# Moving normalisations to ACT, folding the last scale into the weights, and splitting the feed-forward's second products over two PSUM banks

## The chip, the cores and the metric

The kernel runs on one core of a Trainium2 chip. The metric is the device time of one execution in microseconds (us). Engines are named as in the profile: PE (TensorE, the matrix products), PEld (its weight loads), DVE (VectorE), ACT (ScalarE), POOL (GpSimd) and SP (SyncE, which issues most transfers).

## What is computed

The input x has shape 8 x 1024 x 128. It is layer-normalised, goes through two layers of retention and feed-forward, is normalised again and added to x; then a product with sign weights follows on the normalised sum, and is added once more. Cut to what matters:

```python
def attn(x):                       # x: 8 x 1024 x 128, the normalised input
    for i in range(2):
        p = layer_norm(x, ln1_g[i], ln1_b[i]) @ proj_w[i] + proj_b[i]
        q, k, v, xo = split(p, 4)  # 16 heads of 8
        scores = einsum('bhld,bhmd->bhlm', q, k) * decay
        ret = einsum('bhlm,bhmd->bhld', scores, v) * silu(xo)
        x = x + ret @ reto_w[i] + reto_b[i]
        h = layer_norm(x, ln2_g[i], ln2_b[i])
        x = x + gelu(h @ ffn1_w[i] + ffn1_b[i]) @ ffn2_w[i] + ffn2_b[i]
    return layer_norm(x, lnf_g, lnf_b)

def last(x):
    w = where(weights >= 0, 1, -1)
    return clip((x @ w.T) * scale + bias, -100, 100)

x = x + attn(layernorm(x))
return x + last(layernorm(x))
```

The decay makes the scores causal over the whole length of 1024; the kernel computes them in chunks and carries a state from one chunk to the next.

## The kernel before, in words

The eight sequences are split into two streams of four. A step takes 128 positions of all sequences; a tile is 128 positions x 128 features of one sequence, so that a stream has four tiles (TILES) in a buffer of 128 x 512. There are eight steps. Each step has four turns: stream 0 layer 0, stream 1 layer 0, stream 0 layer 1, stream 1 layer 1 (class Turn, lines 53 to 98: c is the turn in the step, i the step).

The work is a software pipeline written out by hand. One phase, `play(s, ...)`, does the retention of turn r = s + 1 and the feed-forward of turn f = s. So each engine has one `play`, and the order of its statements is the order of that engine's queue; semaphores (`wait_ge`, `then_inc`) tie the engines together. `run` (line 238) calls the phases c = 0 to 3 of each step. Some phases carry work at the end of a step besides: `fin` is the final layer norm of a stream that has gone through both layers, `lst` the normalisation before the sign product, `tail` that product and the output. In the steady state c=1 and c=3 have `fin` and `tail`, c=0 and c=2 have `lst`. In c=3 and c=0 the retention is of layer 0; in c=2 and c=3 the next turn begins from the input (layer 0), in c=0 and c=1 from the buffer X of the stream whose feed-forward has just been computed.

PE in a phase (lines 457 to 504): projections of r, transposes, the sign product (`tail`), transposes of Z2, the first feed-forward products into the banks F[0] and F[1] in turn (`ffn1`, lines 295 to 299), two of the four scores between them (line 415), the second feed-forward products of all four tiles into bank F2 (`ffn2`, line 457), two more scores, retention of four tiles (lines 437 to 446, the last of them into F[0]), the transposes of Z1 for the next turn (line 303), the output projection (line 467) and the first projection of the next turn.

ACT (lines 607 to 633): biases of the projections, tanh, one of four spreads of k, four GELUs (line 601, `gelu(0)` to `gelu(3)`), 16 copies that spread v (line 586), then the high part of the transposed Z1 (line 535).

DVE (lines 893 to 959): residual addition and second norm, keys (`kx`), `YS` = product x scale (line 867), the differences `z_l`, sums of states (`half_state`, line 807), gates; for layer 0 `input_normalise`, which writes X (line 704); `final_norm` or `last_norm`; masks of two tiles (`S`, line 825); `add_feed_forward` (line 767), which adds all four tiles in one instruction; the statistics of the next turn (`first_norm`); two more masks; `first_normalise` (Z1, line 698, with line 673 as the instruction) and the gated retention.

POOL (lines 1051 to 1075): the powers -0.5 that turn variances into inverse deviations (line 1001), the additions of biases (line 997), the state, and for `tail` the output: `YB` = YS + bias, a small instruction `held`, the clip `YC`, and `OUT`. SP loads a later step's input when X of both streams (`x0_ok`) and `XRB` have been made from the present one.

Of the kernel before, what the change touches and what calls it, by code (L numbers as in the profile page):

```python
# [100 lines left out]
def retention_ffn(nc, x, columns, rows, consts, proj_w, reto_w, ffn1_w, ffn2_w, sign_w, out):  # L101
# [3 lines left out]
    with ExitStack() as ctx:  # L105
# [6 lines left out]
        def sem(name):  # L112
# [18 lines left out]
        ws_ge = sb("ws_ge", [P, WIDTH])  # L131
        ws = sb("ws", [P, WIDTH])
# [14 lines left out]
        vv1, rs1 = sb("vv1", [P, 2, TILES]), sb("rs1", [P, 2, TILES])  # L147
# [5 lines left out]
        Y3, YG, YS, YB, YC = (sb(n, [P, TILES, WIDTH]) for n in ("Y3", "YG", "YS", "YB", "YC"))  # L153
# [31 lines left out]
        rs0_ok = sem("rs0_ok")  # L185
# [16 lines left out]
        signed, ys_ok, yb_ok, yc_ok, out_ok, xrb_ok = (  # L202
            sem(n) for n in ("signed", "ys_ok", "yb_ok", "yc_ok", "out_ok", "xrb_ok"))
# [6 lines left out]
        PREP_W, PREP_B, PREP_ALL = 1, 3, 10  # L210
# [68 lines left out]
        def _(pe):  # L279
# [49 lines left out]
            def play(s, has_r, has_f, fin, lst, tail):  # L329
# [10 lines left out]
                def z2_transposes():  # L340
                    pe.wait_ge(z2_ok, f.count(2, 1))
                    if f.past():
                        pe.wait_ge(res2, f.count(1, 0))
# [4 lines left out]
                def ffn1(parts):  # L348

                    w = [slice(n * P, (n + 1) * P) for n in range(HC)]  # L350
                    for n in parts:
                        if n == 0:
# [4 lines left out]
                            if tail is not None:  # L357
                                pe.wait_ge(ys_ok, tail.group(1, 1))
# [29 lines left out]
                def z4_transposes():  # L388

                    pe.wait_ge(z4_ok, tail.group(1, 1))  # L390
                    if not has_f:
                        pe.wait_ge(ys_ok, tail.group(1, 0))
                    transposes(F[1], Z4).then_inc(z4_tt, 1)
# [28 lines left out]
                def retention(t):  # L422
# [9 lines left out]
                    pe.wait_ge(masked, r.count(TILES, t + 1))  # L432

# [99 lines left out]
        def _(act):  # L533
            def high_part(dst, src):
                return nc.scalar.activation(dst, src, ACT.Copy)  # L535

            def z1_high(r):
# [17 lines left out]
            def play(s, has_r, has_f, fin, lst, tail):  # L555
# [41 lines left out]
                def gelu(n):  # L597
                    act.wait_ge(ffn1_done, f.count(HC, n + 1))
                    if n == 0 and f.past():
                        act.wait_ge(ffn2_done, f.count(1, 0))  # L600
# [37 lines left out]
            act.dma_start(w2[:, :, :, :], ffn2_w.rearrange("l (c p) n -> p l c n", p=P)).then_inc(params, 16)  # L638
            z1_high(Turn(0, 0))
# [7 lines left out]
        def _(dve):  # L647
# [32 lines left out]

            def first_norm(r):

                st = r.stream
                if r.layer == 0:
                    dve.wait_ge(x_in[st], r.step(16, 16))
                    statistics(xin[st], st1, mv1, ln1, lambda k: r.count(4, k))
                    shifted(vv1[:, X0_PART, :], mv1)
# [4 lines left out]
                else:  # L692
                    dve.wait_ge(res2, r.count(1, -1))
                    statistics(X[st], st1, mv1, ln1, lambda k: r.count(4, k))
                    shifted(vv1[:, 0, :], mv1).then_inc(ln1, 1)

            def first_normalise(r):
                dve.wait_ge(rs1_ok, r.count(1, 1))
                if r.past():
                    dve.wait_ge(z1_t, r.count(1, 0))  # L700
                src = X[r.stream] if r.layer else xin[r.stream]
                normalise(Z1, src, mv1, rs1[:, 0, :]).then_inc(z1_ok, 1)

            def input_normalise(r):

                if r.layer == 0:
                    dve.wait_ge(rs0_ok, r.group(1, 1))
                    normalise(X[r.stream], xin[r.stream], mv1, rs1[:, X0_PART, :]).then_inc(x0_ok, 1)
# [18 lines left out]
            def play(s, has_r, has_f, fin, lst, tail):  # L727
# [35 lines left out]
                def add_feed_forward():  # L763
                    dve.wait_ge(ffn2_done, f.count(1, 1))
                    dve.wait_ge(xb2, f.count(1, 1))
# [383 lines left out]
```

## Time and profile before

| | |
|---|---|
| three runs | 815.22, 818.81, 819.49 us; median 818.81 |
| profiled execution | 819.8 us, of which 818.0 are the span from the first to the last instruction |
| PE, PEld | 742.6 us busy (91%), 622.9 (76%) |
| DVE | 682.7 us (83%) |
| ACT, POOL | 423.0 us (52%), 345.8 us (42%) |

The busy shares say which engine has most to do, not what a stage waits for. A phase of the steady state is read from one start of the output projection to the next; the list of waits then says which engine was idle and what ended the idle time, and the timelines of a phase say in which order the instructions of the others came. The number in brackets at the end of a timeline row is the idle time of that engine before the row, with the instruction that ended it.

### The profile page before, as it was taken

What the parts mean: (1) busy time and instruction counts of PE and PEld (TensorE: products, weight loads), DVE (VectorE), ACT (ScalarE), POOL (GpSimd) and SP (SyncE); (2) the same over time, 40 slices, a digit from 0 to 9 for tenths busy, and PEclk for the clock granted to TensorE, in tenths of its full rate; (3) what the DMA queues carried; (4) which work ended last, traced back from release to release, by engine and by line L of the source; (5) the groups of instructions that cost most, each with busy time, mean ns of one, the idle gap of its engine ahead of it and who ended that gap; (6) DMA issues with size and microseconds to landing.
All of it is one profiled execution on the core that took longest, in us unless ns stands there. A gap on an engine that the chain in (4) does not pass through costs nothing.

```text
span 818.0 us, 34704 instructions
## 1 busy us (share of the span) xinstructions
PE 742.6 (91%) x15040; PEld 622.9 (76%) x15040; DVE 682.7 (83%) x2197; ACT 423.0 (52%) x946; POOL 345.8 (42%) x356
## 2 busy tenths in 40 slices
PE   4899999999989998999989999899989999999973
PEld 3777887878877787877778778777878777778752
DVE  6676699897989889797987989988798888979746
ACT  2366654545565554566445466445546655455610
POOL 6221235353635435353552634445262444526241
PEclk9699999999999999999999999999999999999985
DMA  4000000010000000000000000000000000000000
GB/s 159 3 28 3 2 4 3 3 29 3 28 3 3 28 4 28 3 2 29 27 4 3 29 3 28 4 2 28 3 29 3 2 28 2 29 3 16 2 15 26
DMA packets 19479, 13.34 MB, mean 16 GB/s; under 512 B 768, under 2 KB 18560, under 8 KB 19328
## 3 DMA queue, kind: packets, MB, share of 16 engines
q1 hardware_dynamic: 17600, 9.54, 3.8%
q8 instruction: 119, 1.95, 1.0%
q10 hardware_dynamic: 1728, 1.59, 0.6%
q14 instruction: 32, 0.26, 0.1%
HBM read 6.93 MB, written 4.19 MB: 14 GB/s over the span
## 4 chain that ended last, share of the span: by engine, by line
PE 58%; DVE 28%; issue 7%; ACT 4%; POOL 2%; DMA 1%; DVEq 0%; ACTq 0%; POOLq 0%
PE R L415 13%; PE F L457 12%; DVE Z L673 8%; PE RET L446 4%; PE F L295 4%; ACT z_h L535 3%; DVE st L651 3%; DVE kx L791 3%; PE RET L437 3%; PE F L303 3%; PE R L299 3%; DVE S L825 3%; PE F L296 3%; PE F L299 3%; PE R L303 2%
## 5 line engine op out<-in xcount | busy, mean ns | idle before, releaser
L1001 POOL TENSOR_TENSOR rs<-vv,power 128x4 f32<-128x4 f32 (+1 forms) x144 | 124.9, 892 | 403.7 <-DVE vv L679 338.7
L415 PEld LDWEIGHTS R<-q_in,kx 32*128 32x128 f32 x4096 | 126.7, 191 | 37.7 <-issue 31.9
L586 ACT COPY vx<-vt 32x128 f32<-32x128 f32 x512 | 150.6, 294 | 8.6 <-DVE hbias L724 3.0
L535 ACT ACTIVATE z_h<-F 128x512 fp32r<-128x512 f32 x64 | 38.0, 594 | 215.8 <-PE F L303 215.8
L415 PE MATMUL R<-q_in,kx 32*128 32x64 f32 (+1 forms) x4096 | 136.7, 276 | 10.6 <-DVE half_state L807 8.6
L825 DVE TENSOR_TENSOR S<-R,con 128x768 f32<-128x768 f32 x128 | 116.5, 951 | 30.4 <-PE R L415 29.5
L457 PE MATMUL F<-w,hid 128*128 128x128 f32 x1024 | 122.8, 278 | 0.8 <-ACT hid L601 0.8
L457 PEld LDWEIGHTS F<-w,hid 128*128 128x128 f32 x1024 | 116.7, 192 | 2.7 <-ACT hid L601 1.5
L601 ACT ACTIVATE hid<-F,f1bias 128x512 f32<-128x512 f32 x128 | 84.6, 686 | 51.2 <-PE F L299 50.9
L997 POOL TENSOR_TENSOR X<-X,row 128x512 f32<-128x512 f32 x64 | 82.2, 1284 | 23.9 <-DVE Z L673 23.9
L303 PE MATMUL F<-con,Z 128*128 128x128 f32 x320 | 51.5, 284 | 27.4 <-DVE Z L673 26.6
L673 DVE TENSOR_SCALAR Z<-X,mv,rs 128x128 f32<-128x128 f32 x192 | 67.8, 413 | 4.9 <-POOL rs L1001 0.5
L295 PE MATMUL F<-z_h,w_h 128*128 128x512 f32 x128 | 58.4, 456 | 14.0 <-ACT z_h L535 13.2
L791 DVE TENSOR_SCALAR kx<-k_in,con 128x512 f32<-128x512 f32 x96 | 66.9, 698 | 1.1 <-ACT k_in L552 1.1
L712 DVE TENSOR_TENSOR z_l<-F,z_h 128x512 fp32r<-128x512 f32 x64 | 44.0, 688 | 28.2 <-ACT z_h L535 28.2
L303 PEld LDWEIGHTS F<-con,Z 128*128 128x128 f32 x320 | 37.9, 143 | 37.0 <-DVE Z L673 29.5
L295 PE MATMUL R<-z_h,wp_h 128*128 128x512 f32 x128 | 57.6, 450 | 0.8 <-DVE pbias L977 0.8
L446 PE MATMUL RET<-S,vx 128*32 128x64 f32 (+1 forms) x3072 | 56.4, 212 | 1.8 <-issue 1.5
L299 PE MATMUL R<-z_l,wp_h 128*128 128x512 f32 x128 | 54.5, 426 | 1.6
L446 PEld LDWEIGHTS RET<-S,vx 128*32 128x32 f32 x3072 | 44.5, 111 | 12.1 <-issue 3.4
L296 PE MATMUL R<-z_h,wp_l 128*128 128x512 f32 x128 | 51.6, 403 | 0.0
L296 PE MATMUL F<-z_h,w_l 128*128 128x512 f32 x128 | 51.4, 402 | 0.0
(110 smaller groups left out, 1382.5 us busy)
## 6 DMA issues: line engine op xcount, KB each, us to landing
xin<-x_dram SPq DMA_DIRECT2D x16, 256.0 KB, 3.3
out_dram<-OUT SPq DMA_DIRECT2D x16, 256.0 KB, 2.4
w<-ffn_w_dram ACTq DMA_DIRECT2D x2, 512.0 KB, 7.1
wp<-proj_w_dram ACTq DMA_DIRECT2D x1, 512.0 KB, 4.8
row<-rows_dram SPq DMA_DIRECT2D x1, 512.0 KB, 9.0
con<-consts_dram SPq DMA_DIRECT2D x1, 418.0 KB, 5.2
wo_in<-reto_w_dram SPq DMA_DIRECT2D x1, 128.0 KB, 6.1
ws_in<-sign_w_dram SPq DMA_DIRECT2D x1, 64.0 KB, 6.5
```

Of the source, the lines that this page charges most:

```text
L295: nc.tensor.matmul(dst, w_h, z_h, start=True, stop=False)
L296: nc.tensor.matmul(dst, w_l, z_h, start=False, stop=False)
L299: return nc.tensor.matmul(dst, w_h, z_l, start=False, stop=True)
L303: last = nc.tensor.transpose(dst[:, t * P:(t + 1) * P], src[:, t, :], ident)
L415: mm = nc.tensor.matmul(R[g][:, at:at + w], kx[quad(g), t * CHUNKS + c, :, :], q_in[quad(g), t, c * CHUNK:c * CHUNK + w], start=True, stop ...
L446: mm = nc.tensor.matmul(dst[g * CHUNK:(g + 1) * CHUNK, t * P + c * CHUNK:t * P + c * CHUNK + w], vx[:, t, c, g, :], S[t][:, g, at:at + w], ...
L457: mm = nc.tensor.matmul(F2[:, t * P:(t + 1) * P], hid[:, c, t, :], w2[:, fly, c, :], start=(c == 0), stop=(c == HC - 1), skip_group_check= ...
L586: ins = nc.scalar.copy(vx[j * CHUNK:(j + 1) * CHUNK, :, c, :, j * DH:(j + 1) * DH], v[:, :, :, j, :])
L673: ins = nc.vector.tensor_scalar(dst[:, t, :], src[:, t, :], mv[:, t, 0:1], rs[:, t:t + 1], ALU.subtract, ALU.mult)
L791: ins = nc.vector.tensor_scalar(kx[:, :, j, :], k, con[:, C_JM + j:C_JM + j + 1], None, ALU.mult)
L825: nc.vector.tensor_tensor(S[t][:, :, :].rearrange("p g (h n) -> p g h n", h=HALVES), RB[:, :, at:at + S_TILE].rearrange("p g (h n) -> p g ...
L1001: nc.gpsimd.tensor_tensor(dst, src, power[:, 0:dst.shape[1]], ALU.pow).then_inc(done, 1)
```

## The change

Three things are put together.

1. The normalisations of Z1 (for the projections) and of X from the input go from DVE to ACT, as `Identity(scale * x + bias)` with scale = the inverse deviation and bias = -mean x inverse deviation, one instruction for each tile. DVE makes -mean (`opposite`), POOL multiplies it with the root (`shift`). On ACT the input's normalisation is put between the second and the third GELU, that of Z1 after the copies of v.
2. The sign weights are multiplied by the scale once, at the start (`ws`). Then DVE adds the bias straight to the product (`last_bias`, in the place of `scale_last`), and the addition `YB` on POOL (on DVE in the last phases) goes.
3. The second feed-forward products of tiles 0 and 1 go into F[0], those of tiles 2 and 3 into F2 as before; each pair signals, and DVE adds each pair by itself. Where the next turn is of layer 1 (c=0, c=1), the statistics are made by pairs among these additions. Where it begins from the input (c=2, c=3), its statistics come before the additions.

The core of the diff, in the order PE (`retention`, `ffn2`), ACT (to `first_normalise(r.after(1))`), DVE (to `last_bias`), POOL:

```diff
+                    if t == TILES - 1 and has_f:
+                        pe.wait_ge(res2, f.count(2, 1))
...
+                    dst = (F[0], F2)[t // PAIR]
                     for c in range(HC):
-                        mm = nc.tensor.matmul(F2[:, t * P:(t + 1) * P], hid[:, c, t, :], w2[:, fly, c, :],
+                        mm = nc.tensor.matmul(dst[:, t * P:(t + 1) * P], hid[:, c, t, :], w2[:, fly, c, :],
                                               start=(c == 0), stop=(c == HC - 1), skip_group_check=True)
-                    if t == TILES - 1:
+                    if t % PAIR == PAIR - 1:
                         mm.then_inc(ffn2_done, 1)
...
+            def scaled(dst, src, part):
+                for t in range(TILES):
+                    ins = nc.scalar.activation(dst[:, t, :], src[:, t, :], IDENTITY,
+                                               bias=nm1[:, part, t:t + 1], scale=rs1[:, part, t:t + 1])
+                return ins
+
+            def first_normalise(r):
+                act.wait_ge(nm1_ok, r.count(1, 1))
+                if r.past():
+                    act.wait_ge(z1_t, r.count(1, 0))
+                scaled(Z1, X[r.stream] if r.layer else xin[r.stream], 0).then_inc(z1_ok, 1)
+
+            def input_normalise(r):
+                if r.layer == 0:
+                    act.wait_ge(nm0_ok, r.group(1, 1))
+                    scaled(X[r.stream], xin[r.stream], X0_PART).then_inc(x0_ok, 1)
...
                 if has_f:
-                    for n in range(HC):
-                        gelu(n)
+                    gelu(0)
+                    gelu(1)
+                if has_r:
+                    input_normalise(r)
+                if has_f:
+                    gelu(2)
+                    gelu(3)
...
                     if not r.final:
+                        first_normalise(r.after(1))
                         z1_high(r.after(1))
...
+            def opposite(dst, mv):
+                nc.vector.tensor_scalar(dst[:, :], mv[:, :, 0], -1.0, None, ALU.mult)
...
+                def add_feed_forward(h):
+                    dve.wait_ge(ffn2_done, f.count(2, h + 1))
+                    if h == 0:
+                        dve.wait_ge(xb2, f.count(1, 1))
                     dst = XO if f.layer == LAYERS - 1 else X
-                    nc.vector.tensor_tensor(dst[fst][:, :, :], by_tile(F2[:, :]), X[fst][:, :, :],
-                                            ALU.add).then_inc(res2, 1)
+                    pair = slice(h * PAIR, (h + 1) * PAIR)
+                    nc.vector.tensor_tensor(dst[fst][:, pair, :], by_tile((F[0], F2)[h][:, :])[:, pair, :],
+                                            X[fst][:, pair, :], ALU.add).then_inc(res2, 1)
+
+                def add_and_first_norm(r):
+
+                    add_feed_forward(0)
+                    dve.wait_ge(nm1_ok, r.count(1, 0))
+                    dve.wait_ge(res2, f.count(2, 1))
+                    sums(X[fst], st1, 0).then_inc(ln1, 1)
+                    add_feed_forward(1)
+                    dve.wait_ge(ln1, r.count(4, 1))
+                    mean_and_variance(mv1, st1, 0)
+                    dve.wait_ge(res2, f.count(2, 2))
+                    sums(X[fst], st1, 1).then_inc(ln1, 1)
+                    dve.wait_ge(ln1, r.count(4, 2))
+                    mean_and_variance(mv1, st1, 1).then_inc(ln1, 1)
+                    dve.wait_ge(ln1, r.count(4, 3))
+                    opposite(minus1, mv1)
+                    shifted(vv1[:, 0, :], mv1).then_inc(ln1, 1)
...
-                if has_f:
-                    add_feed_forward()
-                if has_r:
-                    if not r.final:
+                from_input = has_r and not r.final and r.after(1).layer == 0
+                if from_input:
+                    first_norm(r.after(1))
+                if has_f and has_r and not r.final and not from_input:
+                    add_and_first_norm(r.after(1))
+                elif has_f:
+                    add_feed_forward(0)
+                    add_feed_forward(1)
+                if has_r:
+                    if not has_f and not r.final and not from_input:
                         first_norm(r.after(1))
                     mask(2)
                     mask(3)
-                    if not r.final:
-                        first_normalise(r.after(1))
                     apply_gates()
...
+                def last_bias():
+                    dve.wait_ge(signed, tail.group(1, 1))
+                    if tail.past_groups():
+                        dve.wait_ge(yc_ok, tail.group(1, 0))
+                    nc.vector.tensor_tensor(YB[:, :, :], by_tile(F[1][:, :]), over_tiles(row[:, ROW_BI, :]),
+                                            ALU.add).then_inc(yb_ok, 1)
...
+            def shift(part, ready, value, done):
+                pool.wait_ge(ready, value)
+                nc.gpsimd.tensor_tensor(nm1[:, part, :], minus1[:, :], rs1[:, part, :], ALU.mult).then_inc(done, 1)
+
             def first_root(r):
+                if r.past():
+                    pool.wait_ge(z1_ok, r.count(1, 0))
                 inverse_root(rs1[:, 0, :], vv1[:, 0, :], ln1, r.count(4, 4), rs1_ok)
+                shift(0, rs1_ok, r.count(1, 1), nm1_ok)
                 if r.layer == 0:
+                    if r.past_groups():
+                        pool.wait_ge(x0_ok, r.group(1, 0))
                     inverse_root(rs1[:, X0_PART, :], vv1[:, X0_PART, :], ln1, r.count(4, 4), rs0_ok)
+                    shift(X0_PART, rs0_ok, r.group(1, 1), nm0_ok)
...
                 def output():
-                    pool.wait_ge(ys_ok, tail.group(1, 1))
-                    add_row(YB, YS, ROW_BI).then_inc(yb_ok, 1)
                     pool.wait_ge(yb_ok, tail.group(1, 1))
```

Left out are the declarations, the same two lines of `output` on DVE, `input_normalise(r)` taken out of DVE's play, the same statistics with `opposite` in `first_norm`, the three lines that make `ws`, and the waits whose counts become two for each turn.

## Rows read from the trace of the kernel before

**Rows 1.** The page: busy time of PE, and its clock in 40 slices.
```profile
PE 742.6 (91%) x15040; PEld 622.9 (76%) x15040; DVE 682.7 (83%) x2197; ACT 423.0 (52%) x946; POOL 345.8 (42%) x356
...
PEclk9699999999999999999999999999999999999985
```

**Rows 2.** The page: the chain that ended last, by engine.
```profile
PE 58%; DVE 28%; issue 7%; ACT 4%; POOL 2%; DMA 1%; DVEq 0%; ACTq 0%; POOLq 0%
```

**Rows 3.** Stretches (phases c=3, c=0, c=1): us, five engines' busy times, PEclk, DMA.
```profile
491.71:517.82 26.11, 23.09 (x478) 19.61 (x477) 24.92 (x75) 13.37 (x30) 15.04 (x15) 1.00 0.08 23
517.82:540.29 22.47, 22.03 (x466) 18.36 (x465) 18.66 (x66) 12.87 (x29) 6.52 (x7) 1.00 0.01 3
540.29:565.27 24.98, 23.27 (x478) 19.75 (x477) 22.80 (x70) 13.37 (x30) 14.02 (x14) 1.00 0.05 13
```

**Rows 4.** Waits of PE, 100 to 770 us: total, times, longest.
```profile
PE F L303 <- DVE Z L673: 13.8, 15, 1.9
...
PE R L415 <- DVE half_state L807: 8.6, 13, 0.7
```

**Rows 5.** Timeline of PE, 498 to 541 us (start, us, instructions, idle before).
```profile
502.30 1.09 PE L415 MATMUL R<-q_in,kx 32*128 32x64 f32 x32 [0.66 <-DVE half_state L807]
...
517.33 0.65 PE L303 MATMUL F<-con,Z 128*128 128x128 f32 x4 [1.85 <-DVE Z L673]
...
530.02 3.84 PE L457 MATMUL F<-w,hid 128*128 128x128 f32 x32
```

**Rows 6.** Timeline of DVE in phase c=3, 490 to 518 us.
```profile
500.56 1.29 DVE L791 TENSOR_SCALAR kx<-k_in,con 128x512 f32<-128x512 f32 x1
...
512.52 1.81 DVE L825 TENSOR_TENSOR S<-R,con 128x768 f32<-128x768 f32 x2
514.25 3.03 DVE L673 TENSOR_SCALAR Z<-xin,mv,rs 128x128 f32<-128x128 f32 x4
```

**Rows 7.** Timeline of POOL in phase c=3, 490 to 520 us.
```profile
500.27 1.29 POOL L997 TENSOR_TENSOR YB<-YS,row 128x512 f32<-128x512 f32 x1
501.64 0.26 POOL L1005 TENSOR_TENSOR held<-power 128x1 f32<-128x1 f32 x1
501.86 0.61 POOL L1045 TENSOR_SCALAR YC<-YB 128x512 f32<-128x512 f32 x1
...
512.68 2.00 POOL L1001 TENSOR_TENSOR rs<-vv,power 128x4 f32<-128x4 f32 x2 [0.18 <-DVE vv L690]
```

**Rows 8.** Groups of ACT instructions by form: busy us, mean ns, idle before.
```profile
L586 ACT COPY vx<-vt 32x128 f32<-32x128 f32 x512 | 150.6, 294 | 8.6 <-DVE hbias L724 3.0
...
L535 ACT ACTIVATE z_h<-F 128x512 fp32r<-128x512 f32 x64 | 38.0, 594 | 215.8 <-PE F L303 215.8
...
L568 ACT ACTIVATE kx<-k_in,con 128x512 f32<-128x512 f32 x32 | 23.4, 731 | 0.0
...
L552 ACT ACTIVATE q_in<-R,pbias 128x512 f32<-128x512 f32 x32 | 22.1, 690 | 45.6 <-PE R L299 45.6
```

**Rows 9.** Timeline of ACT: the GELUs of phase c=3, then of c=0.
```profile
504.32 1.38 ACT L601 ACTIVATE hid<-F,f1bias 128x512 f32<-128x512 f32 x2 [1.62 <-PE F L299]
...
526.25 1.27 ACT L601 ACTIVATE hid<-F,f1bias 128x512 f32<-128x512 f32 x2 [0.33 <-PE F L299]
528.40 1.39 ACT L601 ACTIVATE hid<-F,f1bias 128x512 f32<-128x512 f32 x2 [0.89 <-PE F L299]
```

**Rows 10.** Stretches of an earlier step, columns as in rows 3.
```profile
417.60:419.40 1.80, 0.00 (x0) 0.00 (x0) 1.80 (x3) 0.00 (x0) 1.67 (x2) 1.00 0.00 0
...
420.50:423.50 3.00, 3.00 (x11) 2.52 (x11) 2.66 (x14) 0.84 (x2) 0.15 (x1) 0.50 0.02 5
```

**Rows 11.** Timeline of the start: DVE's first normalisations, PE's first projection.
```profile
8.47 4.17 DVE L673 TENSOR_SCALAR Z<-xin,mv,rs 128x128 f32<-128x128 f32 x4 [1.20 <-POOL rs L1001]
...
14.59 0.77 PE L295 MATMUL R<-z_h,wp_h 128*128 128x512 f32 x1 [0.78 <-DVE pbias L977]
```

**Rows 12.** Timeline of DVE at the end, the last chain.
```profile
813.34 0.69 DVE L871 TENSOR_TENSOR YB<-YS,row 128x512 f32<-128x512 f32 x1
```

More of the change, by code:

```diff
@@ L131, in retention_ffn @@
         ws_ge = sb("ws_ge", [P, WIDTH])
+        ws_pm = sb("ws_pm", [P, WIDTH])
         ws = sb("ws", [P, WIDTH])
@@ L146, in retention_ffn @@
         X0_PART = 1
-        vv1, rs1 = sb("vv1", [P, 2, TILES]), sb("rs1", [P, 2, TILES])
+        vv1, rs1, nm1 = (sb(n, [P, 2, TILES]) for n in ("vv1", "rs1", "nm1"))
+        minus1 = sb("minus1", [P, TILES])
         vv2, vv3, vv4, rs2, rs3, rs4 = (sb(n, [P, TILES]) for n in ("vv2", "vv3", "vv4", "rs2", "rs3", "rs4"))
@@ L152, in retention_ffn @@
         z4_t = sb("z4_t", [P, GROUP])
-        Y3, YG, YS, YB, YC = (sb(n, [P, TILES, WIDTH]) for n in ("Y3", "YG", "YS", "YB", "YC"))
+        Y3, YG, YB, YC = (sb(n, [P, TILES, WIDTH]) for n in ("Y3", "YG", "YB", "YC"))
         U3 = [sb(f"U3{s}", [P, TILES, WIDTH]) for s in range(STREAMS)]
@@ L201, in retention_ffn @@
             sem(n) for n in ("ln3", "y3_ok", "yg_ok", "u3_ok", "ln4", "z4_ok", "z4_tt", "z4_tok"))
-        signed, ys_ok, yb_ok, yc_ok, out_ok, xrb_ok = (
-            sem(n) for n in ("signed", "ys_ok", "yb_ok", "yc_ok", "out_ok", "xrb_ok"))
+        signed, yb_ok, yc_ok, out_ok, xrb_ok = (
+            sem(n) for n in ("signed", "yb_ok", "yc_ok", "out_ok", "xrb_ok"))
         ident = con[:, C_ID:C_ID + P]
@@ L207, in retention_ffn @@
         PARAMS_IN = 16 * 5
-        PREP_W, PREP_B, PREP_ALL = 1, 3, 10
+        PREP_W, PREP_B, PREP_ALL = 1, 3, 11
         PREP_POOL = 2 * 3
@@ L342, in z2_transposes @@
                     if f.past():
-                        pe.wait_ge(res2, f.count(1, 0))
+                        pe.wait_ge(res2, f.count(2, 0))
                     transposes(F2, Z2, range(PAIR))
@@ L357, in ffn1 @@
                             if tail is not None:
-                                pe.wait_ge(ys_ok, tail.group(1, 1))
+                                pe.wait_ge(yb_ok, tail.group(1, 1))
                         if n >= 2:
@@ L638, in _ @@
             act.dma_start(w2[:, :, :, :], ffn2_w.rearrange("l (c p) n -> p l c n", p=P)).then_inc(params, 16)
+            first_normalise(Turn(0, 0))
             z1_high(Turn(0, 0))
@@ L692, in first_norm @@
                 else:
-                    dve.wait_ge(res2, r.count(1, -1))
+                    dve.wait_ge(res2, r.count(2, -2))
                     statistics(X[st], st1, mv1, ln1, lambda k: r.count(4, k))
+                    opposite(minus1, mv1)
                     shifted(vv1[:, 0, :], mv1).then_inc(ln1, 1)
[L697 to L708, printed above, removed]
             def low_part(r, dst, src, high, sem_h, sem_l):
@@ L901, in play @@
                     if tail is not None:
-                        scale_last()
+                        last_bias()
                     if lst is not None:
@@ L919, in play @@
                 if tail is not None:
-                    scale_last()
+                    last_bias()
                 if has_r and has_f:
@@ L987, in _ @@
             dve.wait_ge(prep, 5)
-            nc.vector.tensor_scalar(ws[:, :], ws_ge[:, :], -1.0, None, ALU.add).then_inc(prep, 1)
+            nc.vector.tensor_scalar(ws_pm[:, :], ws_ge[:, :], -1.0, None, ALU.add).then_inc(prep, 1)
+            dve.wait_ge(prep, 6)
+            nc.vector.tensor_tensor(ws[:, :], ws_pm[:, :], row[:, ROW_SC, :], ALU.mult).then_inc(prep, 1)
             split_weights(w1, COL_G2, w1_g, w1_h, w1_l, 2)
```

23 lines of the change are left out of this document (9 added, 14 removed).

## The prediction

> **What bounds the kernel now.** I read the shares of the engines first, then the chain of waits, then the list of who waited for whom, then one steady step of four phases engine by engine. PE is busy 91% of the span [rows 1] and has most of the chain, DVE the next share [rows 2]. A step shows what lies between: with nothing extra a phase takes 22.47 us [rows 3]. The two phases that also finish the previous step (c=3 and c=1; they add four transposes and the sign product, whose cost on PE stays) take 26.11 and 24.98 us. So PE sets the pace where nothing else is late, and what can be won is the time in which it waits. From 100 to 770 us two such waits are large: 13.8 us in 15 cases on the normalised tile Z, and 8.6 us in 13 cases on half_state [rows 4].
>
> Both are seen in phase c=3. At its end PE stands idle 1.85 us before the transposes of Z1 [rows 5], because DVE takes 3.03 us over the four normalisations after its masks [rows 6]. POOL works at the same time, and DVE operations that read SBUF wait for a POOL instruction to end. The third kx shows it: it starts at 500.56, POOL's YB runs from 500.27 to 501.56, and kx ends at 501.85 [rows 6, 7]. half_state stands behind that kx, and PE idles 0.66 us before the first scores [rows 5].
>
> By the Trainium skill's page SBUF — State Buffer, section Who interferes with whom, the one that issues first holds the shared pair of ports for its whole instruction. The rows agree; the page does not say who comes first when both are ready at once.
>
> **The change, part by part.** The sum is made against the profiled execution, 819.8 us (a span of 818.0), which is 1.0 above the median of 818.81.
>
> Normalisation of Z1 on ACT, all 32 turns. It leaves DVE's queue, and POOL's work no longer stretches it. What do four 128x128 activations with two pointer operands cost? No row has one. The nearest is the 32x128 copy, 294 ns with no pointer; a bias pointer adds 690 less 594, 96 ns [rows 8], so one takes 294 plus 192, 486 ns. Two GELUs in a row take 1.27 us [rows 9], against 0.69 each by the other activation with a bias [rows 8], so neighbours overlap by about 0.11. Four take 0.486 + 3 x 0.38 = 1.63 us. Bounds: 4 x 0.294 = 1.18 from the bare copy, 4 x 0.731 = 2.92 from the 512-column one with a scale pointer [rows 8].
>
> Ahead of it POOL now makes -mean x root. Bounds: the 128x1 multiplication, 0.26 us, and half of the two roots in 2.00 us, 1.00 [rows 7]. I take 0.3, since it is the operation of the first. DVE's new sign change of four means is one small instruction; even at those 0.26 us it changes no order, and I leave it inside the statistics (bounds 0 and 0.3).
>
> Does Z1 then come before PE? In c=3 the statistics are ready no later than POOL's root starts, 512.68 [rows 7]; root 1.0, shift 0.3, ACT 1.63: 515.6, and PE wanted it at 517.33 - 1.85 = 515.48 [rows 5]. That is 0.1 late. ACT has finished its copies to vx by then. What is late next is the masks: the second two start at 512.52 [rows 6] and still stand behind the addition and the statistics, so they come at about the same time, and PE's last retention waits for nothing new. In c=1 the statistics end sooner by half an addition and half the sums, which covers the shift. So 13.8 falls by 13.8 - 7 x 0.1 = 13.1 us. Bounds: if the shift costs 1.0, each of the 14 ends of c=3 and c=1 is up to 0.7 later, and 4.0 are left; at best 13.8.
>
> X0 on ACT, between the second and the third GELU, eight times in c=0 and seven in c=3. ACT's queue is in order, and behind the four stand two GELUs, then the second products on PE. In c=0 the second GELU ends at 527.52, the third began at 528.40, the last ended at 529.79 [rows 9], and PE took the products up at 530.02 [rows 5]: a hole of 0.88 and a slack of 0.23. Four in 1.63 make PE wait 1.63 - 1.11 = 0.52 us, times 8: **+4.2 us**; by the bounds +0.6 to +14.5. In c=3 the hole is 1.62 [rows 9], with the same slack 1.85, so nothing is lost, but only 0.22 of an earlier start can be used. SP's next input loads wait for X0, but also for XRB, which POOL makes a phase later, so no transfer moves; POOL's addition to X waits for X0 too, and stands behind POOL's roots at the phase's end.
>
> The scale folded into the sign weights takes one POOL addition of 1.29 us [rows 7] out of each finishing phase; DVE's instruction at that place stays (bias for scale). kx and POOL's 0.26 and 0.61 us instructions before the output [rows 7] now become ready together. If kx goes first, the 0.66 us of PE's wait are gone; if it loses, it waits some 0.6 for YC in place of 1.0 for YB, and 0.3 are won. I take 0.45 in 7 phases c=1 (3.2) and, for the reason above, 0.22 in 6 phases c=3 (1.3): **-4.5 us**. Bounds 0 and -8.6.
>
> Second products in two banks. PE's instructions stay the same. DVE's first addition and sums now run under the second pair's products, so the statistics end sooner, but PE stands still for Z and not for them: the gain is inside the 13.1 above, and alone I give it nothing (bounds 0 and -13.8). The last retention writes into the bank of the first pair and gains a wait for the first addition; behind it on PE stand the transposes and the projections. In c=3 and c=2 DVE now does the input's statistics before that addition, and still ends it before PE comes, since the masks that follow it on DVE are due sooner. Cost nothing; if DVE were late there, its lateness would be PE's.
>
> Clock: one stretch, 420.5 to 423.5, shows half the granted clock, the lower of the two levels (1.2 against 2.4 GHz), soon after PE stood idle from 417.6 to 419.4 [rows 10]; 3.0 us of work there would be 1.5 us at the full level. The same idle time in rows 5 brought no fall (1.00 in the next phase, [rows 3]). If the idle goes, -1.5 (bounds 0 and -1.5).
>
> Start and end. The first Z takes DVE from 8.47 to 12.64, in turns with POOL's fills, and the first projection starts at 14.59 [rows 11]. On ACT: 8.47 for the root, 0.3, 1.63 and the same 1.95 for transposes and high part give 12.4, 2.2 sooner, if the weights, which DVE now takes up at once, are ready. I take -1.5 (bounds 0 and -2.2). At the end one addition of 0.69 us [rows 12] leaves the last chain and the last residual addition is by halves, 0.3: -1.0.
>
> Sum: -13.1 + 4.2 - 4.5 - 1.5 - 1.5 - 1.0 = -17.4: 802.4 for the profiled execution, 801.4 by the median; I say **802**.
>
> **The rivals.**
> *ACT becomes the bound: slower.* If a 128-column activation with two pointers costs as much as the 512-column one, 0.73 us, four take 2.92: c=0 loses 1.81 x 8 = 14.5, c=3 1.07 x 7 = 7.5, its 1.3 of half_state goes, and Z1 is 1.29 later, which brings back 9.0 of PE's wait in the 7 ends of c=3: -17.4 - 4.2 + 14.5 + 7.5 + 1.3 + 9.0 = +10.7, about 830. It decides from about 0.6 us each. Against it: the copy of 128 columns at 294. Chance 0.05. The Trainium skill's ScalarE: Activation LUTs, Rules for kernel authors, speaks for this rival: additions and products belong on VectorE. The rows do not bear it out here: DVE's 3.03 us beside POOL is longer than the 1.63 worked out above.
>
> *The waits move instead of going.* kx always loses (0 won), DVE's small operations in the new statistics are each held by POOL so that the masks of c=3 come 0.8 us late (5.6 of the 13.1 back), the start wins nothing: -17.4 + 4.5 + 5.6 + 1.5 = -5.8, 813 by the median. For it: POOL works through the end of c=3 [rows 7]. Chance 0.16.
>
> *More than forecast.* kx goes first (4.6 in c=1), four activations take 1.4 (c=0 loses 2.3, c=3 wins 2.7), and the start, whose second slice of 20 us has a clock of 0.6 [rows 1], holds it higher and wins 4: -13.8 + 2.3 - 7.3 - 1.5 - 4 - 1.0 = -25.3, 793.5 by the median. Chance 0.12.
>
> *It does not do what it says.* The sums end sooner and Z leaves DVE, yet PE finds the next late instruction at the same place: 0. Against it: PE's order holds none between the last retention and Z1. Chance 0.05.
>
> **How the numbers follow.** The forecast, 797 to 808, has 0.62. The range, 793 to 814, leaves out the slower case, the last case, half of the best and a little of the second, 0.05 + 0.05 + 0.06 + 0.03. A measurement of this kernel tells some 0.5%, 4 us, from no change: faster 0.62 + 0.12 + 0.14, same 0.02 + 0.05, slower 0.05.
>
> **What would show it.** PE's wait on Z near zero, and none at the end of c=3; phase c=3 about 24.1 us, c=1 about 24.0, c=0 about 23.0 with a new wait of PE for hid before the second products; four normalisations on ACT in 1.6 us; no stretch of half clock after the start. A c=0 above 24, or idle time before the last retention, would show it wrong.

## The result and the profile after

The changed kernel takes **793.5 us** (median of 4, 791.85 to 794.47) against 819.15 for the kernel before beside it: ratio 0.9687 [0.9641, 0.9733], 25.7 us less. Four later runs of the same kernel gave 792.9, 0.9673 [0.9652, 0.9695]. The forecast was 802, and 793 to 814 its range: the sign is right, the change is some 8.5 us larger than forecast, and the median lies half a microsecond inside the near end of the range.

The page of the changed kernel first: busy times, PE's clock in 40 slices, the chain that ended last.

```profile
PE 739.6 (93%) x15040; PEld 622.4 (79%) x15040; DVE 592.8 (75%) x2068; ACT 496.4 (63%) x1138; POOL 331.9 (42%) x390
...
PEclk9599999999999999999999999999999999999995
...
PE 78%; ACT 10%; DVE 5%; issue 5%; DMA 1%; POOL 0%; DVEq 0%; ACTq 0%; POOLq 0%
```

PE is as busy in microseconds as before [rows 1], but in a shorter span. DVE lost 90 us of work, ACT won 73. DVE's share of the last chain fell from 28% [rows 2] to 5%. DVE was no bound by its busy time before; it was late at two places.

How much of the gain is idle time of PE is seen in two stretches that hold nearly the same work of PE, one of the kernel before and one of the kernel after (us, then busy time of PE, PEld, DVE, ACT and POOL, clock, DMA). Before:

```profile
100.00:770.00 670.00, 629.88 (x13132) 529.61 (x13131) 585.33 (x1897) 364.85 (x819) 298.67 (x305) 1.00 0.04 13
```

After:

```profile
95.00:745.00 650.00, 629.48 (x13148) 530.81 (x13147) 506.01 (x1779) 430.93 (x993) 282.80 (x332) 1.00 0.05 13
```

Before, 13132 products took 629.9 us out of 670, and PE idled 40.1. After, 13148 took 629.5 out of 650, and PE idled 20.5. What PE waits for in that stretch after the change (us in all, times, longest):

```profile
PE F L297 <- ACT z_h L540: 11.0, 28, 0.5
PE F L450 <- issue: 2.1, 5, 0.7
PE RET L450 <- issue: 1.5, 3, 0.7
PE R L417 <- issue: 1.2, 7, 0.2
PE F L462 <- ACT hid L623: 0.3, 2, 0.2
PE F L305 <- issue: 0.3, 1, 0.3
```

Both entries of [rows 4] are gone, the 13.8 us for Z and the 8.6 for half_state. The first scores (L417) stand 1.2 us in 7 cases; six more, of 0.11 to 0.15 us, are too short for this list, and the 13 together make 2.0. The transposes of Z1 (L305) wait for no other engine.

The phases c=3, c=0 and c=1, to be held against [rows 3]:

```profile
478.90:502.56 23.66, 22.99 (x478) 19.66 (x477) 19.72 (x69) 16.30 (x38) 12.98 (x16) 1.00 0.09 26
502.56:525.06 22.50, 21.94 (x467) 18.37 (x465) 16.52 (x59) 15.81 (x37) 7.43 (x9) 1.00 0.01 3
525.06:549.40 24.34, 23.25 (x478) 19.75 (x477) 20.18 (x68) 15.01 (x34) 12.57 (x14) 1.00 0.04 12
```

Phase c=3 lost 2.45 us, c=1 0.64, and c=0 nothing either way. This c=1 is the longest of its kind after the change: from the second step on, the mean of c=1 fell from 25.00 to 23.92 us and that of c=3 from 26.07 to 23.94, while that of c=0 stayed (22.61 and 22.57, without the c=0 of the fifth step, which has half clock before). The whole span divides so, by the starts of the first and of the last output projection:

| | before | after | difference | after, second profile |
|---|---|---|---|---|
| to the first output projection | 39.84 (mean clock 0.83) | 39.09 (0.78) | -0.75 | 37.53 (0.82) |
| between | 739.99 | 717.95 | -22.04 | 718.31 |
| from the last one to the end | 38.17 (0.66) | 34.62 (0.77) | -3.55 | 35.78 (0.75) |

On ACT, the four normalisations of X and of Z1 in phase c=3, with the GELUs about the first, and the first GELUs of c=0:

```profile
488.60 1.26 ACT L623 ACTIVATE hid<-F,f1bias 128x512 f32<-128x512 f32 x2 [0.33 <-PE F L301]
489.75 1.64 ACT L544 ACTIVATE X<-xin,nm,rs 128x128 f32<-128x128 f32 x4
491.29 1.25 ACT L623 ACTIVATE hid<-F,f1bias 128x512 f32<-128x512 f32 x2
...
499.61 1.65 ACT L544 ACTIVATE Z<-xin,nm,rs 128x128 f32<-128x128 f32 x4 [2.30 <-POOL nm L1064]
...
510.95 1.26 ACT L623 ACTIVATE hid<-F,f1bias 128x512 f32<-128x512 f32 x2 [0.34 <-PE F L301]
```

Four take 1.64 us; 1.63 was worked out. PE takes up the second products of c=3 and of c=0 here:

```profile
492.59 3.84 PE L462 MATMUL F<-w,hid 128*128 128x128 f32 x32
...
514.94 3.84 PE L462 MATMUL F<-w,hid 128*128 128x128 f32 x32
```

In both phases that is 3.99 us after the first GELU began. That interval is the handle for X0 below. In the kernel before it was 530.02 - 526.25 = 3.77 in c=0 [rows 5, 9], and 4.49 in c=3, with the late scores inside it. The first GELU of that c=3, on ACT's timeline of the kernel before:

```profile
501.44 1.27 ACT L601 ACTIVATE hid<-F,f1bias 128x512 f32<-128x512 f32 x2 [0.33 <-PE F L299]
```

The second products, on PE's:

```profile
505.93 3.84 PE L457 MATMUL F<-w,hid 128*128 128x128 f32 x32
```

### The profile page after: what moved, and what is told of

Read it like the earlier page. It is cut to its first block, busy times and chain, and to the rows that moved or that the text cites. A ratio compares the mean times of both kernels' runs of the same rounds, so it can differ in the third digit from the quotient of the medians.

```text
span 791.7 us, 34924 instructions
## 1 busy us (share of the span) xinstructions
PE 739.6 (93%) x15040; PEld 622.4 (79%) x15040; DVE 592.8 (75%) x2068; ACT 496.4 (63%) x1138; POOL 331.9 (42%) x390
## 4 chain that ended last, share of the span: by engine, by line
PE 78%; ACT 10%; DVE 5%; issue 5%; DMA 1%; POOL 0%; DVEq 0%; ACTq 0%; POOLq 0%
PE F L462 15%; PE R L417 14%; PE RET L450 6%; ACT z_h L540 5%; PE F L297 5%; PE R L301 5%; PE RET L441 4%; PE R L305 4%; PE F L305 4%; PE F L298 3%; PE F L301 3%; DVE z_l L737 3%; PE R L297 3%; PE R L298 3%; ACT hid L623 3%
## 5 line engine op out<-in xcount | busy, mean ns | idle before, releaser
L417 PEld LDWEIGHTS R<-q_in,kx 32*128 32x128 f32 x4096 | 126.9, 190 | 31.1 <-issue 25.2
L417 PE MATMUL R<-q_in,kx 32*128 32x64 f32 (+1 forms) x4096 | 136.7, 276 | 4.1 <-DVE S L869 1.9
L623 ACT ACTIVATE hid<-F,f1bias 128x512 f32<-128x512 f32 x128 | 82.5, 683 | 28.5 <-PE F L301 28.4
L305 PE MATMUL F<-con,Z 128*128 128x128 f32 x320 | 51.6, 284 | 10.7 <-DVE Z L702 8.4
L835 DVE TENSOR_SCALAR kx<-k_in,con 128x512 f32<-128x512 f32 x96 | 58.7, 612 | 0.0
L305 PEld LDWEIGHTS F<-con,Z 128*128 128x128 f32 x320 | 37.9, 143 | 19.0 <-DVE Z L702 9.6
L544 ACT ACTIVATE Z<-X,nm,rs 128x128 f32<-128x128 f32 x64 | 26.4, 483 | 38.8 <-POOL nm L1064 38.8
```

The lines of the kernel that those rows point to most:

```text
L305: last = nc.tensor.transpose(dst[:, t * P:(t + 1) * P], src[:, t, :], ident)
L417: mm = nc.tensor.matmul(R[g][:, at:at + w], kx[quad(g), t * CHUNKS + c, :, :], q_in[quad(g), t, c * CHUNK:c * CHUNK + w], start=True, stop ...
L623: nc.scalar.activation(hid[:, n, :, :], by_tile(F[n % 2][:, :]), ACT.Gelu, bias=f1bias[:, fly * HC + n:fly * HC + n + 1]).then_inc(gelu_ok, 1)
```

## The experiments

The theory after the result: PE's two waits were all that DVE cost, Z1 on ACT and the removed addition end them, and X0 on ACT is nearly free. The rivals: the two banks do it; the parts replace one another; X0's move itself brings something. Medians in the order in which the kernels are told:

| kernel | us | ratio to before |
|---|---|---|
| e3, Z1 on DVE | 798.6 | 0.9754 [0.9709, 0.9799] |
| e8, Z1 and X0 on DVE | 796.7 | 0.9736 [0.9704, 0.9767] |
| e7, third part alone | 804.8 | 0.9823 [0.9788, 0.9859] |
| e9, all but the third part | 793.7 | 0.9680 [0.9648, 0.9711] |
| e1, one bank | 794.2 | 0.9699 [0.9657, 0.9742] |
| e10, order of c=2 and c=3 as before | 796.1 | 0.9714 [0.9681, 0.9747] |
| e2, X0 on DVE | 791.5 | 0.9666 [0.9623, 0.9708] |
| e5, X0 made twice on ACT | 823.2 | 1.0056 [1.0029, 1.0083] |
| e4, scale and bias as before | 800.8 | 0.9773 [0.9726, 0.9820] |
| e6, X0 on DVE, YC after kx | 788.25 | 0.9631 [0.9604, 0.9658] |
| e11, YC after kx | 792.0 | 0.9658 [0.9639, 0.9677] |
| e12, the changed kernel again | 792.9 | 0.9673 [0.9652, 0.9695] |

**e3: Z1 back on DVE.**
The call leaves ACT's play and stands after `mask(3)` in DVE's.
```diff
-                        first_normalise(r.after(1))
...
                     mask(3)
+                    if not r.final:
+                        first_normalise(r.after(1))
```


> Z1 is normalised on DVE again, behind the fourth mask; all else as in the changed kernel. Theory A: in c=3 the masks end at about 500.3 in the trace of the changed kernel, POOL's additions run from 500.8 to 503.3 and stretch the four normalisations to up to 3.0 us, so Z1 comes at 503.3 where PE wants it at 502.1: 1.2 us in 7 phases, and 0.3 to 0.5 in the 7 ends of c=1: 803 to 806. Theory B (the earlier statistics and the lighter DVE are enough): PE waits less than 0.3 us on Z1 anywhere, 796 or less.

It took 798.6, 5 us more, between the two theories. What PE waits for, 95 to 745 us:

```profile
PE F L305 <- DVE Z L701: 4.8, 10, 0.9
```

That is 4.8 us, not 13.8, and most of it is not in c=3, where theory A put the most. The four normalisations on DVE's timeline, of a c=3 and of a c=1:

```profile
501.32 2.06 DVE L701 TENSOR_SCALAR Z<-xin,mv,rs 128x128 f32<-128x128 f32 x4
...
641.76 2.70 DVE L701 TENSOR_SCALAR Z<-X,mv,rs 128x128 f32<-128x128 f32 x4
```

The transposes that take them up, on PE's:

```profile
503.44 0.66 PE L305 MATMUL F<-con,Z 128*128 128x128 f32 x4 [0.20 <-DVE Z L701]
...
644.52 0.66 PE L305 MATMUL F<-con,Z 128*128 128x128 f32 x4 [0.85 <-DVE Z L701]
```

In c=3 they are stretched to 2.06 us, not to the 3.03 of [rows 6], and PE's wait there is 0.20, not 1.85. In c=1 they take 2.70 (2.52 in the kernel before), and six waits there make 3.4 of the 4.8 us. Something else in the change had already brought Z1 forward in c=3, and not in c=1. The next four kernels look for it.

**e8: Z1 and X0 back on DVE.** The edits of e2 (below) and e3 together.

> X0 and Z1 both back on DVE; the folded scale and the two banks stay. Theory A, additive: 793.5 - 2 + 5 = 796.5 us. Theory B, X0 (four more normalisations on DVE in c=3 and c=0) makes Z1 late as well: 800 to 806 us, with PE waiting 16 us or more for Z against the 13.5 of e3.

796.7, as the sum of the two says: theory A. The medians of e8 and e3 do not tell 2 us apart, but the trace shows where they come from: from the first GELU to the second products c=0 takes 3.79 us on the mean, against 4.00 in e3, and 8 x 0.21 is 1.7. PE's wait for Z is 4.8 us again, all of it in c=1.

**e7: the third part alone.** Two banks, pairs and the new order, with X0 and Z1 on DVE and `YS` and `YB` as in the kernel before. As in e3 and e8, DVE's `opposite` and POOL's `shift` stay, though nobody uses their result for Z1 any more.

> The third part alone: second products in two banks with the additions and statistics by pairs, with X0 and Z1 on DVE and the scale and bias as in the kernel before. Theory A, the parts add up: the changed kernel's 793.5 less what e2, e3 and e4 gave back (-2, +5, +7.3), 804 us. Theory B, the parts replace one another (Z1 on DVE is only affordable while DVE has no X0 and no late bias): 810 to 816 us, with PE waiting 10 us or more for Z, and 8 for half_state.

804.8: theory A, and a surprise for the forecast, which gave this part nothing by itself. It brings 15 us when nothing else is changed; between the first and the last output projection the profiled execution is 10.8 us shorter (729.17 against 739.99). PE's waits, 95 to 745 us:

```profile
PE F L297 <- ACT z_h L540: 10.0, 27, 0.4
PE R L417 <- DVE half_state L861: 9.1, 13, 0.7
PE F L305 <- DVE Z L699: 3.6, 6, 0.9
```

Z's wait is 3.6 in place of 13.8, and half_state's stands as it was. In the kernel before, some 10.5 of the 13.8 us stood in c=3; here none does, and the 3.6 are all in c=1. In phase c=3 the normalisations follow the masks at once, and they are no longer stretched:

```profile
505.81 1.10 DVE L699 TENSOR_SCALAR Z<-xin,mv,rs 128x128 f32<-128x128 f32 x4
```

**e9: everything but the third part.** One bank, and the statistics of the next turn after both additions in every phase; Z1 and X0 on ACT, scale folded. The addition stays in two halves.
```diff
-                    dst = (F[0], F2)[t // PAIR]
+                    dst = F2
...
-                    dve.wait_ge(ffn2_done, f.count(2, h + 1))
+                    dve.wait_ge(ffn2_done, f.count(2, 2))
...
-                if from_input:
-                    first_norm(r.after(1))
-                if has_f and has_r and not r.final and not from_input:
-                    add_and_first_norm(r.after(1))
-                elif has_f:
+                if has_f:
                     add_feed_forward(0)
                     add_feed_forward(1)
...
-                    if not has_f and not r.final and not from_input:
+                    if not r.final:
```


> The changed kernel without its third part's order: second products in one bank, both additions after the last product, and the statistics of the next turn after the additions in every phase, as in the kernel before; Z1 and X0 stay on ACT and the scale stays folded. Theory A, once Z1 is on ACT the order brings nothing: 797 us or less. Theory B, the statistics behind the additions make Z1 late for PE by some 0.6 us in 15 ends of phases and 0.5 in 8 others: 802 to 807 us, with PE waiting 10 us or more before the transposes of Z1 beyond what the start and the end have.

793.7: theory A. The same part that brings 15 us alone brings nothing that can be told once Z1 is on ACT. Z1 in phase c=3 on ACT's timeline:

```profile
502.60 1.65 ACT L544 ACTIVATE Z<-xin,nm,rs 128x128 f32<-128x128 f32 x4 [2.85 <-POOL nm L1059]
```

The transposes that take it up, on PE's:

```profile
504.76 0.66 PE L305 MATMUL F<-con,Z 128*128 128x128 f32 x4
```

Z1 ends at 504.25, half a microsecond before PE takes it up. So two parts of the change cure one wait, and either is enough for most of it: the third part ends it in c=3, Z1 on ACT in c=1 too. Whether the pairs or the order do it in e7 was not tried by themselves. That c=1, which has the pairs and not the new order, is no shorter in e7 (25.12 us on the mean, 25.00 before) speaks for the order.

**e1: one bank** (the first two edits of e9 alone, and the additions read that bank), and **e10: the order of c=2 and c=3 as before**, with two banks.

> The second products go into one bank again, and both additions wait for all four tiles; all else as in the changed kernel. Theory A (PE sets the pace and Z1 on ACT has time to spare): the statistics of c=0 and c=1 end about 0.7 us later, Z1 in c=0 then ends some 0.4 us before PE wants it, in c=1 about 1 us, so PE waits nowhere: 793.5, at most 2 us more. Theory B (the split over two banks is itself what freed PE): the wait of PE on Z1 comes back in c=0 and c=1, 0.5 us or more in each of 15 ends, 801 or more.

> Only the order in c=2 and c=3 undone: the statistics of the input come after the two additions, as before; two banks, pairs in c=0 and c=1, and all else of the change stay. Theory A, the order in these two phases is what makes Z1 early: 799 to 803 us, PE waiting for Z at the ends of c=3. Theory B, ACT's Z1 has slack there even so: 796 us or less.

e1 took 794.2, e10 796.1. Neither shows a wait for Z between 95 and 745 us, which is theory A of e1 and theory B of e10. Both intervals overlap that of the changed kernel, so the 2.6 us of e10 are not told from nothing.

**e2: X0 back on DVE.**
The call leaves ACT's play (between `gelu(1)` and `gelu(2)`) and stands ahead of the final norm in DVE's.
```diff
-                if has_r:
-                    input_normalise(r)
...
+                if has_r:
+                    input_normalise(r)
                 if fin is not None:
                     final_norm()
```


> X0 is normalised on DVE again, at its old place; all else as in the changed kernel. Theory A: DVE stands idle 0.67 us before the masks of c=3 and 1.6 us in c=0, so 1.1 us more there delays the first masks by 0.4 us at most and PE not at all; ACT's GELUs no longer stand behind it: 792 to 794. Theory B (DVE's queue was the bound in c=3, and X0 leaving it was needed): 1.1 us in each of 7 phases c=3, 801.

791.5, 2 us less, within what can be told. The interval from the first GELU to the second products says what it can be made of: it is 489.74 - 485.77 = 3.97 in c=3 and 512.02 - 508.22 = 3.80 in c=0, against 3.99 in both phases with X0 on ACT. X0 on ACT costs 0.19 in each c=0, 1.5 us in eight, and next to nothing in c=3. The first GELU of c=0, on ACT's timeline:

```profile
508.22 1.27 ACT L623 ACTIVATE hid<-F,f1bias 128x512 f32<-128x512 f32 x2 [0.34 <-PE F L301]
```

The second products, on PE's:

```profile
512.02 3.84 PE L462 MATMUL F<-w,hid 128*128 128x128 f32 x32
```

**e5: X0 made twice on ACT**, first into a spare buffer.
```diff
+                    scaled(SPARE, xin[r.stream], X0_PART)
                     scaled(X[r.stream], xin[r.stream], X0_PART).then_inc(x0_ok, 1)
```


> The changed kernel with the four normalisations of X0 on ACT made twice (first into a spare buffer, then into X), so that ACT has 1.64 us more to do between the second and the third GELU, in 15 phases. Theory A, ACT has no slack there (the step of the prediction that gave X0 +4.2 us had only its size wrong): each of the 15 phases is longer by 1.5 us or so, +20 to +24, 814 to 818 us, and PE waits for hid before the second products. Theory B, ACT has slack of more than a microsecond there: 802 us or less. Removing X0 from ACT (e2) brought nothing, and this tells whether that was slack or an exchange of one wait for another.

823.2: theory A and 5 us beyond. PE's wait for hid, 95 to 745 us:

```profile
PE F L463 <- ACT hid L625: 22.1, 14, 1.7
```

Two such places on PE's timeline:

```profile
147.37 5.46 PE L463 MATMUL F<-w,hid 128*128 128x128 f32 x32 [1.69 <-ACT hid L625]
...
321.01 3.84 PE L463 MATMUL F<-w,hid 128*128 128x128 f32 x32 [1.50 <-ACT hid L625]
```

Nearly all of a second set is paid, 1.58 us a time: the first set had used the slack up. The rest is the clock. After 4 of the 14 waits the same products run partly at half clock, at 147.37 the 32 of them 5.46 us in place of 3.84. The stretches there:

```profile
147.00:150.00 3.00, 2.63 (x17) 2.63 (x18) 0.64 (x1) 2.90 (x11) 0.00 (x0) 0.75 0.00 0
150.00:153.00 3.00, 3.00 (x25) 2.88 (x27) 1.04 (x4) 2.02 (x7) 0.00 (x0) 0.68 0.00 0
```

(1 - 0.75) x 3 + (1 - 0.68) x 3 = 1.7 us, and the sets after the other three waits took 5.35 to 5.47 us. The middle part holds one more such wait ahead of 95 us, 2.11 us at 52.48, and its products took 5.47. So 22.1 + 2.1 + 5 x 1.7 = 32.7, less the 1.7 that the changed kernel itself waits for hid in these phases, gives 31.0 of the 31.8 us by which the middle part is longer, 749.72 against 717.95.

**e4: `YS` and `YB` back, the scale not folded.**
```diff
-                    nc.vector.tensor_tensor(YB[:, :, :], by_tile(F[1][:, :]), over_tiles(row[:, ROW_BI, :]),
-                                            ALU.add).then_inc(yb_ok, 1)
+                    nc.vector.tensor_tensor(YS[:, :, :], by_tile(F[1][:, :]), over_tiles(row[:, ROW_SC, :]),
+                                            ALU.mult).then_inc(ys_ok, 1)
...
+                    pool.wait_ge(ys_ok, tail.group(1, 1))
+                    add_row(YB, YS, ROW_BI).then_inc(yb_ok, 1)
```


> Product times scale on DVE, then the addition of the bias as an instruction of its own on POOL, as before; all else as in the changed kernel. Theory A: the third kx waits again for that addition, PE stands 0.65 us before the first scores in 13 phases, 0.5 more than now: 800, and PE's wait on half_state is back at 8 us or more. Theory B (with DVE relieved, the wait is hidden, or ACT's GELUs take it up in c=3): 796 or less.

800.8, 7.3 us more: theory A. PE's wait of [rows 4] is back as it was:

```profile
PE R L417 <- DVE half_state L851: 9.1, 13, 0.7
```

**e6 and e11: POOL's `held` and `YC` wait for the third kx**, in e6 with X0 on DVE, in e11 with X0 on ACT.
```diff
                     pool.wait_ge(yb_ok, tail.group(1, 1))
+                    if has_r:
+                        pool.wait_ge(kx_dve, r.count(1, 1))
```
In the changed kernel the third kx does lose to POOL. DVE's rows in c=3:

```profile
486.71 0.48 DVE L835 TENSOR_SCALAR kx<-k_in,con 128x512 f32<-128x512 f32 x1
487.72 0.79 DVE L835 TENSOR_SCALAR kx<-k_in,con 128x512 f32<-128x512 f32 x1
```

POOL's rows there:

```profile
487.46 0.19 POOL L1051 TENSOR_TENSOR held<-power 128x1 f32<-128x1 f32 x1
487.62 0.61 POOL L1099 TENSOR_SCALAR YC<-YB 128x512 f32<-128x512 f32 x1
```

YC ends at 488.23, kx at 488.51, 0.31 us longer than the one before it; PE's first scores then stand 0.17 us.

> X0 back on DVE as in e2 (791.5 us), and POOL's held and YC wait until DVE's third kx has ended, so that the kx no longer waits for them. Theory A, the 2.0 us that PE waits in 12 phases before the first two scores come from that order on the shared port: 789 to 790.5 us, and the wait in that place goes to under 0.5 in all. Theory B, the waits are issue time of PE and half_state is not what ends last: the same as e2, 791 to 793.

> The changed kernel with one wait added: POOL's held and YC come after DVE's third kx. X0 stays on ACT. Theory A, the place of X0 and the order of kx are independent: 793.5 less the 2.9 us that the order brought between e2 and e6, 790.6 us, and the middle part of the span 714 to 715.5 us. Theory B, with X0 on ACT the first scores coming earlier only makes the hole between the GELUs longer or shorter and the second products end at the same time: 793 us or more in c=3 (X0 on ACT is what ends last there), 792 to 793 in all.

e6 took 788.25: theory A, the fastest of all, and PE has no wait before the first scores. e11 took 792.0 against 792.9 for the changed kernel beside it, theory B. Its kx is as short as e6's (0.48), but the 0.17 us have moved. PE's waits, 95 to 745 us:

```profile
PE F L462 <- ACT hid L623: 1.2, 7, 0.2
```

PE's timeline in c=3:

```profile
485.74 1.09 PE L417 MATMUL R<-q_in,kx 32*128 32x64 f32 x32
...
489.61 3.84 PE L462 MATMUL F<-w,hid 128*128 128x128 f32 x32 [0.17 <-ACT hid L623]
```

The second products again begin 3.99 us after the first GELU (485.62). With X0 between the GELUs ACT's queue alone takes that long, and scores that come sooner end in a wait for hid. In the c=1 of that step, where ACT has no X0, the early kx does shorten the interval, to 536.12 - 532.37 = 3.75 from 3.97 in the changed kernel. In e6 the interval of c=3 is 485.70 - 481.95 = 3.75. In c=3 X0 on DVE (3.97) and an early kx (3.99) pay together, not one by one. In e6 DVE's four normalisations of X0 take 2.53 us beside POOL in c=3, against 1.11 in e2, and nobody waits for them there.

**e12: the changed kernel again.**

> The changed kernel once more, unaltered, beside e11. If the time of the first output projection (39.09 us in its first profile, 36.1 to 39.2 in the others) follows from the program, it is 39.0 to 39.2 again; if it follows from the clock that the execution happened to be granted in the second slice, it can be 36 to 38. The median is expected at 792 to 795 us by either.

The same program reaches its first output projection at 37.53 us, not 39.09. The start as a stretch (columns as above) in the first profile:

```profile
0.00:39.09 39.09, 27.32 (x412) 23.66 (x413) 20.46 (x55) 15.96 (x37) 20.72 (x26) 0.78 0.25 85
```

In the second:

```profile
0.00:37.53 37.53, 25.19 (x412) 21.69 (x413) 20.50 (x55) 15.97 (x37) 20.70 (x26) 0.82 0.26 88
```

412 products took 27.32 us in the one and 25.19 in the other, at clocks of 0.78 and 0.82, and the times of DVE, ACT and POOL agree within 0.04 us. This is the granted clock of the execution, and no part of the change.

## Why the prediction came out as it did

The mechanism was right: PE's waits for Z and for half_state, and the terms that end them. The sizes were off in four terms, nearly all to the same side. Against the profiled executions:

| term | forecast | measured |
|---|---|---|
| PE's wait for Z | -13.1 | -13.8 |
| X0 on ACT, in c=0 | +4.2 | 8 x 0.22 = +1.8 |
| half_state | -4.5 | 13 waits of 0.66 are now 0.11 to 0.18: -6.7 |
| clock in mid-run | -1.5 | no such stretch left; before, 420 to 423 and 423 to 426 us had 0.56 and 0.87, which is -1.7 |
| start | -1.5 | -0.75, in the second profile -2.3 |
| end | -1.0 | -3.55, in the second profile -2.4 |

The four terms of the middle sum to -14.9 in the forecast and to -20.4 as measured; the middle part lost 22.0.

- *Z1 on ACT.* Four in 1.63, the shift in 0.3 (0.20 measured) and the masks in time all held. "0.1 late" was too careful: Z1 ends at 501.26, and PE takes it up at 502.07; even without the third part it is half a microsecond early (e9).
- *X0, "four in 1.63 make PE wait 1.63 - 1.11 = 0.52 us".* **This step failed.** The duration was right and the room was read wrong. The overlap of neighbours was counted inside the four and not at their two ends: X0 starts 0.11 before the GELU pair ends and the next pair 0.10 before X0 ends. And the second pair takes 1.25 where it took 1.39 [rows 9], since its second GELU no longer waits for PE. 0.11 + 0.10 + 0.14 is 0.35, of which 0.05 is left unused ahead of the products: the interval became 3.99 instead of the 3.77 + 0.52 = 4.29 of the forecast. Phase c=0 came out at 22.50, not 23.0, with hardly a wait for hid. That it is no longer than before, though the interval grew by 0.22, is not X0's doing: what follows the start of the second products took 10.27 us in that c=0 before and 10.12 here, and from 9.97 to 10.96 in other phases c=0 of the two kernels.
- *half_state, "only 0.22 of an earlier start can be used" in c=3.* It failed by the same number: from 4.49 down to 3.99 there was room for 0.50. The order was left open in the forecast, which took a middle value: kx goes last, but it is held 0.31 us by held and YC, not 0.6. In both finishing phases 0.66 [rows 5] became 0.11 to 0.18; the 0.45 taken for c=1 fits, the 0.22 for c=3 was half of it. That X0 on ACT sets a floor in c=3 was right, and e11 shows it.
- *The two banks and the order at nothing.* Right beside the other parts (e9), wrong as a property of the part: alone it brings 15 us (e7), by ending the wait in c=3. The bound of -13.8 for it was the size of the wait that it can end.
- *Start and end.* The first projection starts at 12.62 instead of 14.59, 2.0 sooner (2.2 was the bound). Whether that reaches the first output projection hangs on the clock, which the sum had left as it was. At about the same clock (0.83 before, 0.82 in the second profile) it does: -2.3. At the end the last part ran at a mean clock of 0.66 before and 0.77 after, and that makes most of the -3.55: in the last feed-forward, from PE's first product to the start of the second products, it took 6.94 us before, 4.64 after and 5.80 in the second profile. From there to the end it is 24.63, 23.65 and 23.64 us, so that the term itself, the addition and the halves, was right at -1.0. What raised the clock stays open.

The total of the rival "more than forecast", 793.5, was met by luck and not by its route: kx did not go first, four activations did not take 1.4, the start won no 4 us, and in the profiled executions 2.3 us of the gain are clock at the end, which no rival held. "The waits move instead of going" is refuted for Z; for half_state it is true of 2.0 us. "ACT becomes the bound" decides at 0.6 us an activation; they took 0.48. e5 shows how near it stands by another way: a second 1.64 us there makes the kernel 0.6% slower than before.

The prediction's sentence that DVE operations that read SBUF wait for a POOL instruction is too wide. The kx and the normalisations do; but in the same phase of the kernel before the four statistics of xin took 0.86 us at 510.42, beside POOL's YG, and those of XO 0.86 at 505.65, with POOL idle.

Two pages of the Trainium skill bear on this. By the Trainium skill's ScalarE: Activation LUTs, Rules for kernel authors, additions and products belong on VectorE. Here X0 fits that (0.19 us less in each c=0 in e2, though the median's 2 us are within what can be told), and Z1 does not (e3, 5 us more on DVE), since PE waits for it while POOL works. The Trainium skill's SBUF — State Buffer, Who interferes with whom, gives ScalarE read and write ports that it shares with no engine. The trace agrees: the 128 normalisations of Z1 on ACT took 477 to 496 ns each, whatever POOL did, while four of X0 on DVE took 1.11 us in e2 and 2.53 in e6.

## What to carry to other kernels

Cost a step put into another engine's queue by the interval between two fixed events there (first GELU to second products), before and after, with the overlap of neighbours at both its ends; adding up durations and holes missed it by 0.3 us in each of 15 phases. Where two parts of a change cure the same wait, what one is worth has no single answer: run each alone and each left out, and read the wait phase by phase: its total hid that one part cures c=3 only. And a cure upstream pays only if the next queue on the way has room, so move the neighbour (X0) before polishing the order (kx).

## What was not expected of the hardware

The clock makes a wait dearer than its length, but not each time: in e5 PE stood still 1.47 to 1.71 us before each of the four sets of products that ran partly at the lower clock, and 1.45 to 1.67 before the ten others between 95 and 745 us, which ran at full clock (one is at 321.01 above). The length of the idle time alone does not tell them apart, and what does stays open.

The start of one and the same program took 37.53 and 39.09 us, by the clock alone, and that of e11, whose edit comes into play only later, 36.05 at a mean clock of 0.86. So one profile of a start cannot show a gain of 1.5 us.
